# An audio tower in one kernel: first loads on two DMA queues, gate products after the second convolution, transposed copies before the first statistics

**Profile.** The page is one execution under the profiler, slowest core; times in us unless marked ns, Lnnn a source line. Parts: engine busy times, 40 slices in busy tenths (PEclk is TensorE's granted clock), DMA queues, the critical chain, the costliest instruction groups (busy, mean ns, idle before and its releaser), DMA issues.

```text
span 203.6 us, 5202 instructions
## 1 busy us (share of the span) xinstructions
PE 171.5 (84%) x1790; PEld 146.4 (72%) x1791; DVE 129.4 (64%) x460; ACT 86.8 (43%) x177; POOL 89.7 (44%) x132
## 2 busy tenths in 40 slices
PE   7887989999999989999999998993558799899200
PEld 4435866996996967997997997982548479799100
DVE  0146049569739957847847938779558998688200
ACT  2041537632762721641641731712235478796000
POOL 8212153008127518118128127141334777777770
PEclk9999999999999999999999999999576999999955
DMA  5999997029922812632002002002521567764210
GB/s 156 320 355 382 218 337 248 2 55 377 335 73 72 278 37 78 184 130 81 0 0 78 0 0 78 0 29 83 178 78 36 175 195 226 224 187 139 79 47 0
DMA packets 22410, 28.26 MB, mean 139 GB/s; under 512 B 2223, under 2 KB 20215, under 8 KB 22136
## 3 DMA queue, kind: packets, MB, share of 16 engines
q1 hardware_dynamic: 19752, 21.69, 35.4%
q0 software_dynamic: 2640, 6.34, 8.5%
HBM read 20.62 MB, written 8.31 MB: 142 GB/s over the span
## 4 chain that ended last, share of the span: by engine, by line
PE 59%; DVE 18%; issue 6%; DMA 6%; POOL 3%; ACT 2%; SPq 2%; POOLq 1%; DVEq 0%; ACTq 0%
PE ps L866 37%; PE ps L842 7%; DMA wprojb_sb<-in_wprojb_dram 4%; PE ps L1038 4%; DVE stats L529 3%; POOL out_dram L396 3%; PE ps L922 2%; PE ps L1035 2%; PE ps L1068 2%; PE ps L904 2%; PE ps L1010 2%; DVE att L561 2%; DMA xb<-sorted_rows 2%; DVE xb L808 1%; DVE rden L558 1%
## 5 line engine op out<-in xcount | busy, mean ns | idle before, releaser
L368 POOL DMA_INDIRECT sorted_rows<-row,pos x24 | 24.1, 1002 | 42.7 <-DVE pos L616 32.1
L396 POOL DMA_INDIRECT out_dram<-xb,token x31 | 30.2, 973 | 10.0 <-issue 7.0
L866 PE MATMUL ps<-wqkg_hi,xT_hi 128*128 128x264 f32 (+1 forms) x96 | 28.6, 298 | 1.4 <-DVE xT_lo L760 1.4
L382 POOL TENSOR_TENSOR hb<-h,bias_bc 128x256 f32<-128x256 f32 x24 | 16.9, 739 | 25.9 <-DVE row L581 14.5
L866 PE MATMUL ps<-wqkg_hi,xT_lo 128*128 128x264 f32 (+1 forms) x96 | 27.2, 283 | 0.0
L866 PE MATMUL ps<-wqkg_lo,xT_hi 128*128 128x264 f32 (+1 forms) x96 | 27.2, 283 | 0.0
L866 PE MATMUL ps<-wexp_hi,xT_hi 128*128 x62 | 20.9, 336 | 1.3 <-DVE xb L808 1.1
L866 PEld LDWEIGHTS ps<-wqkg_hi,xT_hi 128*128 128x128 f32 x96 | 18.1, 189 | 4.5 <-issue 4.5
L842 PE MATMUL ps<-xb,filt 128*32 128x256 f32 x320 | 19.5, 382 | 1.9 <-DMA xb<-in_x_dram 1.9
L513 ACT ACTIVATE sxn<-xb 128x256 f32<-128x256 f32 x31 | 18.4, 595 | 2.4 <-DMA xb<-sorted_rows 2.3
L866 PEld LDWEIGHTS ps<-wqkg_lo,xT_hi 128*128 128x128 f32 x96 | 18.2, 189 | 0.0
(11 more groups left out here) (156 smaller groups left out, 438.7 us busy)
## 6 DMA issues: line engine op xcount, KB each, us to landing
xb<-in_x_dram SPq DMA_DIRECT2D x16, 640.0 KB, 7.6
xb<-sorted_rows SPq DMA_DIRECT2D x31, 129.5 KB, 2.6
xb<-in_x_dram SPq DMA_DIRECT2D x8, 256.0 KB, 5.1
wexp<-in_wexpT_dram SPq DMA_DIRECT2D x2, 1024.0 KB, 7.2
sorted_rows<-zero_row SPq DMA_DIRECT2D x1, 1036.0 KB, 13.6
wqkg<-in_wqkgT_dram SPq DMA_DIRECT2D x2, 388.0 KB, 3.8
out_dram<-xb,token POOLq DMA_INDIRECT x31, 3.1
sorted_rows<-row,pos POOLq DMA_INDIRECT x24, 2.7
```

The costliest lines, as they stand in the source:

```text
L368: pool.indirect_dma_start(sorted_rows, bass.IndirectOffsetOnAxis(ap=pos[a][:, t:t + 1], axis=0), row[a][:, t, :], None, bounds_check=E * R ...
L382: ins = nc.gpsimd.tensor_tensor(hb[n][:, t * C:(t + 1) * C], h[n][:, t * C:(t + 1) * C], bias_bc[:, :], ALU.add)
L396: pool.indirect_dma_start(out_rows, bass.IndirectOffsetOnAxis(ap=token[u][:, 0:1], axis=0), y[u], None, bounds_check=NTOK - 1, oob_is_err= ...
L866: ins = nc.tensor.matmul(o, lhsT[l](k), rhs[r](k), start=i == 0, stop=i == len(terms) - 1)
```

**Starting point.**

| | before |
|---|---|
| time, median of 3 (lowest to highest) | 204.17 us (203.74 to 204.52) |
| profiled execution, its own time | 205.46 us |
| its span | 203.6 us |
| PE (TensorE matmul) busy | 171.5 us, 84% of the span |
| PEld (TensorE weight load) busy | 146.4 us, 72% |
| DVE (VectorE) busy | 129.4 us, 64% |
| ACT (ScalarE) busy | 86.8 us, 43% |
| POOL (GpSimd) busy | 89.7 us, 44% |
| DMA | 28.26 MB, mean 139 GB/s |

**Computes.**

```python
h = two levels of: 8-tap filter along the 750 rows, stride 2        # 750 -> 378 -> 192
n = layernorm(h)                                                    # over the 256 channels
q, k, v = split(relu(n @ qkv_weight.T))                             # 32 heads of 8
vk = einsum('bnhe,bnhd->bhed', pad_ones(v), k)                      # linear attention
a = vk @ q;  a = a[..., :8] / (a[..., 8:] + 1e-15)
h = h + a @ proj_weight.T + proj_bias
n = layernorm(h)
chosen = argmax(n @ gate_w.T)                                       # one of 8 experts
h = h + n + n @ expert_w[chosen].T
```

**Patch.** It touches the first two steps. The first loads are issued by two engines: SyncE keeps one half of the weights, the ends of pair 0, the identity (split off the constants) and all of pair 1; ScalarE issues the second taps, the other half of the weights and the middle rows of pair 0. The rest of the constants and `wprojb` now follow pair 1. The gate products move from `step(-1)` to behind the convolution of pair 1, into another bank, and their copy and the use of it for the scores move with them. In `step(-1)` the standard deviation (ScalarE) and the statistics (VectorE) of pair 0 come after the copies of its transposes, as does `bias_cols`, and ScalarE copies each half of the weights when that half is centred. The wait for the remaining constants moves to the first key-value product of heads.

```diff
@@ -245,25 +245,35 @@
 
             return bass.AP(tensor=row.tensor, offset=row.offset, ap=[[by, MID], [1, width]])
 
+        def load_weights(eng, k):
+            eng.dma_start(wqkg[k][:, :], wqkgT[k * P:(k + 1) * P, :]).then_inc(S["wqkg_loaded"], 16)
+
+        def load_ends(eng, s, a):
+
+            eng.dma_start(xb[a][:, 0:Q:NJ, :], xp[s][0:P, :, :]).then_inc(x_loaded[a], 16)
+
+        def load_middle(eng, s, a, b):
+
+            eng.dma_start(xb[a][:, NJ * b + 1:NJ * (b + 1), :],
+                          xp[s][FIRST:N, b, :].rearrange("(j p) c -> p j c", p=P)).then_inc((x_loaded, x_rest_loaded)[b][a], 16)
+
         @block.sync
         def _(sp):
 
             sp.dma_start(levels[:, :], windows(taps[0, :], 2 * P)).then_inc(S["taps_loaded"], 16)
-            sp.dma_start(second[:, :, :], windows(taps[1, :], 2 * GRP, 1).rearrange("m (o k) -> m o k", k=2)).then_inc(S["taps_loaded"], 16)
 
             def load(s, a):
-                xs = xp[s]
-                sp.dma_start(xb[a][:, 0:Q:NJ, :], xs[0:P, :, :]).then_inc(x_loaded[a], 16)
+
+                load_ends(sp, s, a)
                 for b in range(2):
-                    sp.dma_start(xb[a][:, NJ * b + 1:NJ * (b + 1), :],
-                                 xs[FIRST:N, b, :].rearrange("(j p) c -> p j c", p=P)).then_inc((x_loaded, x_rest_loaded)[b][a], 16)
-
-            for k in range(KC):
-                sp.dma_start(wqkg[k][:, :], wqkgT[k * P:(k + 1) * P, :]).then_inc(S["wqkg_loaded"], 16)
-            load(0, 0)
-            sp.dma_start(consts[:, :], const_c).then_inc(S["const_loaded"], 16)
+                    load_middle(sp, s, a, b)
+
+            load_weights(sp, 0)
+            load_ends(sp, 0, 0)
+            sp.dma_start(consts[:, 0:P], const_c[:, 0:P]).then_inc(S["ident_loaded"], 16)
+            load(1, 1)
+            sp.dma_start(consts[:, P:], const_c[:, P:]).then_inc(S["const_loaded"], 16)
             sp.dma_start(wprojb_sb[:, :, :], wprojb.rearrange("(k p) o -> p k o", p=P)).then_inc(S["wprojb_loaded"], 16)
-            load(1, 1)
             sp.dma_start(bias_bc[:, :], bias.rearrange("(a k) -> a k", a=1).to_broadcast([P, C])).then_inc(S["bias_loaded"], 16)
             sp.dma_start(wproj, wprojT.rearrange("(k p) o -> p k o", p=P)).then_inc(S["wproj_loaded"], 16)
             sp.dma_start(wexp, wexpT[0:P, :]).then_inc(S["wexp_loaded"], 16)
@@ -384,6 +394,7 @@
                     ins.then_inc(S["hb_ready"], 1)
                 if isinstance(s, int) and s in (0, 1):
 
+                    pool.wait_ge(S["ident_loaded"], 16)
                     pool.wait_ge(S["wexp_loaded"], 16 * (s + 1))
                     own_channel = wexp.rearrange("p (e c) -> p e c", c=C)[:, :, s * P:(s + 1) * P]
                     nc.gpsimd.tensor_tensor(own_channel, own_channel, ident.rearrange("p (a c) -> p a c", a=1).to_broadcast([P, E, P]), ALU.add).then_inc(S["wexp_plus"], 1)
@@ -404,6 +415,10 @@
         @block.scalar
         def _(act):
 
+            act.dma_start(second[:, :, :], windows(taps[1, :], 2 * GRP, 1).rearrange("m (o k) -> m o k", k=2)).then_inc(S["taps_loaded"], 16)
+            load_weights(act, 1)
+            for b in range(2):
+                load_middle(act, 0, 0, b)
             act.wait_ge(S["eps_ready"], 1)
             nc.scalar.activation(root[:, :], eps_t[:, :], ACT.Sqrt)
             act.wait_ge(S["filt_ps"], 1)
@@ -450,8 +465,8 @@
             def step(s, a, turn, now=True, prev=True, nxt=True, old=True):
                 n = 1 - a
                 if isinstance(s, int) and s == -1:
-                    act.wait_ge(S["centred"], KC)
                     for k in range(KC):
+                        act.wait_ge(S["centred"], k + 1)
                         nc.scalar.activation(wqkg_hi[:, k, :], wqkg[k][:, :], ACT.Copy).then_inc(S["wqkg_hi_ready"], 1)
                 if isinstance(s, int) and s == 0:
                     act.wait_ge(S["kv_ones"], 8)
@@ -473,7 +488,7 @@
                 if now:
                     if not (isinstance(s, int) and s == 0):
                         keys_values_all(s, a)
-                if nxt:
+                if nxt and not (isinstance(s, int) and s == -1):
                     act.wait_ge(S["var1_ready"], s + 2)
                     nc.scalar.activation(std1[n][:, :], mv1[n][:, :, 1], ACT.Sqrt, bias=eps_t[:, 0:1]).then_inc(S["std1_ready"], 1)
                 if now:
@@ -487,6 +502,9 @@
                 if nxt:
                     act.wait_ge(S["t1_done"], s + 2)
                     nc.scalar.activation(xT_hi[n][:, :, :], flip_ps, ACT.Copy).then_inc(S["xT_hi_ready"], 1)
+                if isinstance(s, int) and s == -1:
+                    act.wait_ge(S["var1_ready"], s + 2)
+                    nc.scalar.activation(std1[n][:, :], mv1[n][:, :, 1], ACT.Sqrt, bias=eps_t[:, 0:1]).then_inc(S["std1_ready"], 1)
                 if isinstance(s, int) and s == 0:
                     act.wait_ge(S["wproj_loaded"], 16)
                     nc.scalar.activation(wproj_hi[:, :, 0:C], wproj, ACT.Copy)
@@ -702,14 +720,10 @@
                     for k in range(KC):
                         dve.wait_ge(S["wqkg_mean"], 1)
                         nc.vector.tensor_tensor(wqkg[k][:, :], wqkg[k][:, :], mean_ps[:, 0:WIDE], ALU.subtract).then_inc(S["centred"], 1)
-                    dve.wait_ge(S["wprojb_loaded"], 16)
-                    nc.vector.tensor_copy(bias_cols[:, :, :], wprojb_sb[:, :, C:].to_broadcast([P, KC, P])).then_inc(S["bias_cols_ready"], 1)
                     for k in range(KC):
                         dve.wait_ge(S["wqkg_hi_ready"], k + 1)
                         nc.vector.tensor_tensor(wqkg_lo[:, k, :], wqkg[k][:, :], wqkg_hi[:, k, :].bitcast(F32), ALU.subtract).then_inc(S["wqkg_split"], 1)
-                if isinstance(s, int) and s == 0:
-                    token_scores(s, a)
-                if nxt:
+                if nxt and not (isinstance(s, int) and s == -1):
                     dve.wait_ge(S["h_ready"], s + 2)
                     stats(lambda t: h[n][:, t * C:(t + 1) * C], stats1[n], "stats1_done")
                     mean_var(stats1[n], mv1[n], s + 2, "stats1_done", "var1_ready")
@@ -719,10 +733,10 @@
                     second_rstd_shift(s - 2, a)
                 if prev and not now:
                     places(s, a, rank_late)
-                if isinstance(s, int) and s == -1:
+                if isinstance(s, int) and s == 0:
                     dve.wait_ge(S["gate_done"], 1)
-                    nc.vector.tensor_copy(gate_out[:, :], b7[:, 0:(KC + 1) * E]).then_inc(S["gate_out_ready"], 1)
-                if now and not (isinstance(s, int) and s == 0):
+                    nc.vector.tensor_copy(gate_out[:, :], b2[:, RANK:RANK + (KC + 1) * E]).then_inc(S["gate_out_ready"], 1)
+                if now:
                     token_scores(s, a)
                 if old and now:
                     places(s, a, rank_early)
@@ -758,6 +772,13 @@
                 if nxt:
                     dve.wait_ge(S["xT_hi_ready"], s + 2)
                     nc.vector.tensor_tensor(xT_lo[n][:, :, :], flip_ps, xT_hi[n][:, :, :].bitcast(F32), ALU.subtract).then_inc(S["xT_lo_ready"], 1)
+                if isinstance(s, int) and s == -1:
+                    dve.wait_ge(S["h_ready"], s + 2)
+                    stats(lambda t: h[n][:, t * C:(t + 1) * C], stats1[n], "stats1_done")
+                    mean_var(stats1[n], mv1[n], s + 2, "stats1_done", "var1_ready")
+                    first_rstd(s + 1, n)
+                    dve.wait_ge(S["wprojb_loaded"], 16)
+                    nc.vector.tensor_copy(bias_cols[:, :, :], wprojb_sb[:, :, C:].to_broadcast([P, KC, P])).then_inc(S["bias_cols_ready"], 1)
                 if isinstance(s, int) and s == 0:
                     dve.wait_ge(S["wproj_hi_ready"], 1)
                     nc.vector.tensor_tensor(wproj_lo[:, :, 0:C], wproj, wproj_hi[:, :, 0:C].bitcast(F32), ALU.subtract)
@@ -922,16 +943,16 @@
                         ins = nc.tensor.transpose(flip_ps[:, m, t * P:(t + 1) * P], h[b][:, t * C + m * P:t * C + (m + 1) * P], ident)
                 ins.then_inc(S["t1_done"], 1)
 
-            def gate_products():
+            def gate_products(o):
 
                 pe.wait_ge(S["wprojb_loaded"], 16)
                 pe.wait_ge(S["centred"], KC)
                 for m in range(KC):
                     for k in range(KC):
-                        nc.tensor.matmul(b7[:, m * E:(m + 1) * E], wprojb_sb[:, k, m * P:(m + 1) * P], wqkg[k][:, GATE:GATE + E], start=k == 0, stop=k == KC - 1)
+                        nc.tensor.matmul(o[:, m * E:(m + 1) * E], wprojb_sb[:, k, m * P:(m + 1) * P], wqkg[k][:, GATE:GATE + E], start=k == 0, stop=k == KC - 1)
                 pe.wait_ge(S["bias_cols_ready"], 1)
                 for k in range(KC):
-                    ins = nc.tensor.matmul(b7[:, KC * E:(KC + 1) * E], bias_cols[:, k, :], wqkg[k][:, GATE:GATE + E], start=k == 0, stop=k == KC - 1)
```

(14 more changed lines are left out.)

**After the run.** New time over old: 1.0129, so slower.

The changed kernel takes 206.76 us (median of 4, 205.95 to 207.34) against 203.95 us before (203.49 to 204.52, 4 runs). The ratio is 1.0129, 95% interval 1.0092 to 1.0165: slower by 2.8 us in the medians, 2.6 us by the ratio, and outside the predicted range of 202.4 to 205.8 us.

What follows compares the result with a forecast made beforehand. It took the first step as bound by the first pair's loads, then a chain of single operations. Its terms, -1.9 + 1.1 + 0.6 = -0.2 us, gave 203.9 us, range 202.4 to 205.8.

Steps and rivals of the forecast that it cites:

- a later second half: First convolution: the second half's load lands 0.6 us later, because the second pair (1.5 MB) now runs beside the first.
- even sharing of the queues: First loads: about 1 MB more moves before the first pair completes, 2.3 us instead of 0.6, 205.6 us; slower overall 0.30.
- the 0.5 us that the prediction gave: First loads: issuing them on two queues only makes them start about 0.5 us earlier.
- two queues add no bandwidth: First loads: the DMA engines already move 360 GB/s between 4 and 6 us, so a second queue adds none.
- The gate products: Between second convolution and queries: they and the wait for scores make the attention product 1.1 us later, via bd.
- the second pair's transposes: After the second convolution, at 30.23 us before the change: estimated 0.9 us later.
- the first attention product: Behind the second pair's queries: it waits for bd and was estimated 1.1 us later.
- The new order: First step: xT_hi follows the transposes instead of waiting for the standard deviation and statistics, 1.9 us gained.
- a shift of the start reaches the end: TensorE is busy at nine tenths in most slices up to 150 us, so a shifted start should carry through.

**Why the prediction was wrong.**

**The main cause.** The new loads cost 2.6 us: with the first loads back in their old order on one queue, and the rest of the change kept, the kernel took 204.14 us instead of 206.76, the same as before (204.18 us). They cost in two ways. The second pair's load now runs beside the first pair's middle rows, and the second half of the first pair lands at 13.5 us in the mean of three traces instead of 12.1 us in the mean of four: 1.4 us on the path. And since its first half lands earlier, TensorE has a gap of 2.27 us between the two halves. In the changed kernel's trace the granted clock fell to 0.50 (1.2 GHz) from 14.2 to 17.4 us after it, and the chain from the landing up to the first key matmul took 6.73 us. With ten idle-filling matmuls in the gap the clock was 1.00 and the chain took 5.32 us: 1.41 us more on the path where the clock falls. It does not fall each time: with the gap filled the kernel took 206.17 us, so in the medians 0.6 of the 2.6 us are the gap's and 2.0 us are not. Of these 2.0 us the later landing shows 1.4; the other 0.6 us stay open.

**Loads, the mis-sized step.** The prediction added up 0.6 us for a later second half; 1.4 us were measured. It named even sharing of the queues as the strongest way to end slower, with 2.3 us, and left it out of the sum. That is what happened: from 8 to 12 us the two queues moved 0.70 MB each, in 705 and 699 packets. The price of 2.3 us was too high. Up to the landing 3.82 MB had been moved in the changed kernel's trace, against 3.10 MB in the mean of four traces with the old loads: 0.72 MB more, not 1 MB, or an estimated 2.1 us at 350 GB/s. From this goes a lead larger than the 0.5 us that the prediction gave: the new loads had moved 3.35 MB by 12 us, the old ones 3.09 MB, an estimated 0.7 us. That the second pair is what delays the first is shown: held back until the first pair had landed, with both queues in use, it left the first pair complete by about 10.4 us and the first key matmul at 15.7 us. The prediction's premise that two queues add no bandwidth holds in part: the DMA engines moved 350 GB/s from 8 to 12 us in the changed kernel and 363 GB/s before, but from 6 to 8 us 363 instead of 267 GB/s. The Trainium skill, "DMA: Bandwidth & Descriptors", section "Queues, rings and completion order", says that each DMA engine takes turns between the queues that have work for it; the trace agrees, with 0.70 MB for each queue.

**The clock, the step that was missing.** The prediction had no term for it. It took every duration of TensorE and the spacing of the warm-up matmuls as unchanged, though an earlier first half and a later second half must open a gap between them. At the low clock the second half of the convolution took 2.06 us instead of 1.49 us, and the warm-up matmuls behind it, which otherwise end with the copy of h or soon after, held the transposes back to 17.07 us, 0.76 us after h was there. The Trainium skill, "TensorE: Matmul & The Clock Gate", section "What's actually happening", says that the clock is halved by a gate that watches how busy the engine was; the trace agrees, at 0.50. Of two traces with this gap the clock fell in one; in the other, of the kernel with the gate products put back, it stayed at 1.00. The changed kernel's four executions lie in two pairs, 205.95 and 206.28, 207.25 and 207.34 us. The ten of the kernel with the gate products put back lie in two groups too, 204.6 to 205.1 and 206.0 to 206.3 us, with one at 205.67; the traced one without a fall is in the lower, the traced one of the changed kernel, with the fall, in its upper. The executions with the loads put back (203.84 to 204.62 us) and with the gap filled (205.86 to 206.67 us) lie within 0.8 us each and show no such groups; the 21 of the kernel before spread further, from 203.58 to 205.24 us. That fits a fall in some executions, but only one of each kernel was profiled, so it is not shown.

**The gate products: right in kind, too small.** The prediction gave 1.1 us for moving them behind the second convolution. In the traces the way from the first key matmul to the third pair's convolution is 14.53 us with them there and 13.03 to 13.05 us without, 1.48 us more. The medians give less: 1.17 us between the kernels with and without the move on the old loads (204.14 and 202.97 us), 0.92 us on the new ones, where a clock that falls in some executions blurs the medians. The path is the foreseen one: the second query product waits for scores, and the attention products for bd. Counted from the first key matmul, the second pair's transposes come 1.05 us later (0.9 forecast) and the first attention product 1.41 us later (1.1 forecast). Why it is larger was not tried by itself.

**The new order: right.** The prediction gave 1.9 us to copying the first transposes before the statistics. The way from the landing to the first key matmul fell from 7.13 to 5.32 us, 1.8 us. The prediction had this chain start at the landing of the second half. In the trace of the kernel before, what held the copy back runs from the statistics over wqkg_lo and bias_cols back to the load of `wprojb`, for which VectorE waited until 14.15 us; the new order takes all of this off the path:

```profile
14.15 0.29 DVE L706 COPY bias_cols<-wprojb_sb 128x256 f32<-128x256 f32 x1 [2.97 <-DMA wprojb_sb<-in_wprojb_dram]
```

That order alone makes the kernel faster: 202.97 us, ratio 0.9945 (0.9926 to 0.9965), about 1.2 us in the median. The 0.6 us between the trace and the median stay open; both traced executions of the kernel before (205.46 and 204.7 us) were longer than its median.

**The sum.** In medians: 204.21 us before, 202.97 with the order alone, 204.14 with the gate products moved too, 206.76 with the new loads as well, or -1.2, +1.2 and +2.6 us. The prediction had -1.9, +1.1 and +0.6 us; that the first two nearly cancel came out, so the loss is that of the loads. Its time of 203.9 us is a slip of 0.1 us: 204.17 less 0.2 is 204.0. That a shift of the start reaches the end was right: behind the last pair's convolution the span is 93.8 us long before, 93.7 after, and 93.8 with the order alone.

**What to carry to other kernels.**

While the DMA engines are full, a second queue mainly decides what shares with what, and a load that is needed later should not run beside the one that is needed now, nor be held so long that the engines stand idle. If one of two inputs of TensorE comes earlier and the other later, ask what its clock may do after the gap between them, and price the work behind it at the lower clock too. And in a change of several parts, time the parts: here one of three was a gain, one took it back, and one made the loss.

**What the runs showed of the hardware.**

The same loads in the same order landed at 11.63, 11.96, 12.05 and 12.64 us in four traces, a spread of 1.0 us; in the two traces of the kernel before, 12.64 and 11.96 us, the executions took 205.46 and 204.7 us, so it carries to the end. A single trace of each kernel would have put the loads' delay at half of what it is.

After the same gap of 2.27 us on TensorE, from about 11.1 to 13.4 us, the granted clock fell to 0.50 in one execution and stayed at 1.00 in another.

With work on both queues, the sixteen DMA engines moved 0.70 MB for each from 8 to 12 us, although the load that was needed first stood in one of them.
